# Attention: the fp16 high part of one chunk in five is rounded by VectorE instead of computed by ScalarE

**Profiler page.** How to read it: one execution, slowest core, us unless ns; L and a number is a source line. 1 busy time by engine, 2 the same in 40 slices (tenths; PEclk the granted TensorE clock), 3 DMA queues, 4 the chain that set the end, 5 groups by cost and what they waited for, 6 DMA issues and landing times. The chain is left out here.

```text
span 3764.3 us, 65598 instructions
## 1 busy us (share of the span) xinstructions
PE 3074.1 (82%) x22308; PEld 2314.6 (61%) x22309; DVE 1880.9 (50%) x4289; ACT 817.4 (22%) x1614; POOL 487.2 (13%) x252
## 2 busy tenths in 40 slices
PE   4999998789999999999995583957788878765786
PEld 3655654447778888788884462746556665554565
DVE  7677766751121111211116554255777787777342
ACT  1000001110010000110011241001545654452353
POOL 2010110000001010011104422010000000002222
PEclk7999999999999999999996695978889888885798
DMA  4011122001100000000002364010000000003665
GB/s 106 18 59 42 53 66 63 1 25 48 48 19 20 24 28 13 17 25 25 25 1 57 118 208 119 13 62 9 13 13 13 1 13 13 13 9 96 180 185 125
DMA packets 78471, 186.61 MB, mean 50 GB/s; under 512 B 8400, under 2 KB 49598, under 8 KB 75256
## 3 DMA queue, kind: packets, MB, share of 16 engines
q1 hardware_dynamic: 54902, 98.69, 8.3%
q10 hardware_dynamic: 13530, 50.47, 4.9%
q0 software_dynamic: 9888, 35.49, 4.0%
HBM read 138.33 MB, written 50.10 MB: 50 GB/s over the span
## 5 line engine op out<-in xcount | busy, mean ns | idle before, releaser
L1457 PE MATMUL ps<-whi,hT_hi 128*125 128x384 f16 (+1 forms) x1840 | 619.8, 337 | 25.8 <-DVEq L1243 13.1
L1458 PE MATMUL ps<-wlo,hT_hi 128*125 128x384 f16 (+1 forms) x1840 | 618.9, 336 | 0.0
L1459 PE MATMUL ps<-whi,hT_lo 128*125 128x384 f16 (+1 forms) x1840 | 618.5, 336 | 0.0
L1532 PE MATMUL ps<-y_hi,adj 125*125 125x384 f16 (+1 forms) x1500 | 496.3, 332 | 20.5 <-DVE y_lo L1022 20.5
L1533 PE MATMUL ps<-y_lo,adj 125*125 125x384 f16 (+1 forms) x1500 | 495.7, 331 | 0.0
L1033 DVE SCALAR_TENSOR_TENSOR acc<-ps,inv_cnt,acc 125x384 f32 (+1 forms) x180 | 115.2, 640 | 521.2 <-PE ps L1533 521.2
L438 POOL CAST whi<-wraw 128x2304 f16<-128x2304 f32 (+4 forms) x40 | 84.2, 2105 | 2239.8 <-PE ps L1459 2144.7
L1457 PEld LDWEIGHTS ps<-whi,hT_hi 128*125 (+1 forms) x1840 | 253.2, 138 | 95.8 <-issue 26.4
L1458 PEld LDWEIGHTS ps<-wlo,hT_hi 128*125 (+1 forms) x1840 | 253.3, 138 | 65.3 <-issue 0.6
L1459 PEld LDWEIGHTS ps<-whi,hT_lo 128*125 (+1 forms) x1840 | 252.9, 137 | 64.8
L774 ACT ACTIVATE p_hi<-ps 125x500 f16<-125x500 f32 x300 | 268.6, 1057 | 7.1 <-PE ps L1759 7.1
(11 more groups left out here) (279 smaller groups left out, 6382.8 us busy)
## 6 DMA issues: line engine op xcount, KB each, us to landing
wraw<-in_rel SPq DMA_DIRECT2D x6, 1568.0 KB, 6.9
wraw<-in_wi SPq DMA_DIRECT2D x8, 1152.0 KB, 5.7
w_raw<-in_wo SPq DMA_DIRECT2D x8, 1152.0 KB, 8.2
wraw<-in_w SPq DMA_DIRECT2D x8, 1152.0 KB, 6.0
w_raw<-in_w SPq DMA_DIRECT2D x8, 1152.0 KB, 8.4
wraw<-in_rel SPq DMA_DIRECT2D x6, 1344.0 KB, 6.2
wraw<-in_rel SPq DMA_DIRECT2D x6, 1152.0 KB, 5.6
token_rows<-packed_rows SPq DMA_DIRECT2D x20, 336.0 KB
```

Of the source, the lines that this page charges most:

```text
L1457: pe.matmul(p, xh, wh, start=first, stop=False)
L1458: pe.matmul(p, xh, wl, start=False, stop=False)
L1459: return pe.matmul(p, xl, wh, start=False, stop=last)
L1532: pe.matmul(ps[:TP, 2 + u, 0:Oc], x, ys_hi[:TP, s, 0:Oc], start=(s == 0), stop=False)
```

**Old kernel.**

| what | value |
|---|---|
| time, median of 3 runs (lowest to highest) | 3762.2 us (3759.28 to 3763.52) |
| profiled execution's own time | 3766.08 us |
| its span | 3764.3 us |
| PE busy | 3074.1 us (82%) |
| DVE busy | 1880.9 us (50%) |
| ACT busy | 817.4 us (22%) |
| POOL busy | 487.2 us (13%) |
| mean granted TensorE clock | 0.891 |

**Reference program.**

```python
scale = hd ** (-0.5)
...
attn = jax.nn.softmax(jnp.einsum('bhqd,bhkd->bhqk', q, k) * scale, axis=-1)
o = jnp.einsum('bhqk,bhkd->bqhd', attn, v).reshape(Bx, Nx, C)
```

**Change tried.** For the last chunk of each unit (kp = 4) ScalarE leaves out the fp16 exponential. VectorE waits for the fp32 one, copies it to fp16 into p_hi, waits for that copy, and then subtracts as before.

```diff
                             act.wait_ge(sem("s_full"), 5 * n + kp + 1)
-                            act.activation(p_hi[:TP, h2, 2 * kp:2 * kp + 2, 0:QC], p.rearrange("p (a b) -> p a b", b=QC),
-                                           ACT.Exp, scale=HD ** -0.5).then_inc(sem("p_high"), 1)
+                            if kp < 4:
+                                act.activation(p_hi[:TP, h2, 2 * kp:2 * kp + 2, 0:QC], p.rearrange("p (a b) -> p a b", b=QC),
+                                               ACT.Exp, scale=HD ** -0.5).then_inc(sem("p_high"), 1)
...
                         dve.wait_ge(sem("exp_done"), 5 * n + kp + 6)
+                        if kp == 4:
+                            dve.tensor_copy(p_hi[:TP, h2, 8:10, 0:QC],
+                                            p32[:TP, (5 * h2 + 4) % 4, :].rearrange("p (a b) -> p a b", b=QC)
+                                            ).then_inc(sem("p_rounded"), 1)
+                            dve.wait_ge(sem("p_rounded"), n + 1)
                         dve.tensor_tensor(p_lo[:TP, h2, 2 * kp:2 * kp + 2, 0:QC],
```

**Predicted.** ScalarE was taken to bound the attention loop before the change, VectorE after it in most units. Twelve units saving 6 us and 48 losing 2.4 us net about -3 us from 3762, giving 3759 us, range 3749 to 3771.

**Outcome.** About level: a run takes 0.33% less time than it did.

| | before | after |
|---|---|---|
| time, median of 7 runs (lowest to highest) | 3761.79 us (3756.97 to 3763.52) | 3749.2 us (3745.49 to 3754.46) |
| span of the profiled execution | 3764.3 us | 3752.6 us |
| ACT busy | 817.4 us | 794.7 us |
| DVE busy | 1880.9 us | 1893.8 us |
| first fp32 exponential to last scaling of the attention, starts | 2695.6 to 3347.7: 652.1 us | 2699.6 to 3337.8: 638.2 us |

The ratio is 0.9967, with a 95% interval of 0.9957 to 0.9977: the kernel became 12.6 us, a third of a per cent, faster. The attention stretch became 13.9 us shorter; the rest of the two spans differs by 2.2 us the other way.

The account below looks back on a forecast made before the run.

Parts of the forecast that it names:

- The likeliest case: Whole kernel: time stays within 0.2% of the old one, chance 0.55; the point forecast was 3759 us.
- the case that was given 0.22: Whole kernel: faster by over 0.2%, chance 0.22.
- a loop whose cost is hidden: VectorE's attention loop: should the cost of its turn be hidden, the kernel would end near 3750 us.
- ScalarE set the pace: Attention loop: ScalarE runs back to back, 4.80 us per unit; one exponential less makes it 4.32 us.
- VectorE would become the limit: Attention loop: with the copy and its wait added, VectorE limits at about 4.85 us per unit, just above the old 4.80.
- VectorE would need 4.85 us per unit: Attention loop: VectorE's own work of 4.3 us per unit plus 0.58 us added by the change.
- The copy with its wait: VectorE, last chunk of each unit: 0.42 us for copying 500 columns plus 0.16 us waiting for its own result.
- the subtraction: VectorE, attention loop: subtractions follow each other every 0.62 us, and five make 3.1 us per unit.
- The loop's turn: VectorE, attention loop: two reciprocal-multiply pairs take 1.38 us where the loop turns instead of 1.02, taken as loop cost, not a wait.
- the scaling: VectorE, each unit: two reciprocal-multiply pairs take 1.02 us, or 1.2 us on average with the loop's turn.
- The first two units of each pair of heads: Attention, no reciprocals between them: ScalarE still rules, 12 x 0.48 = 6 us saved; the other 48 units lose 2.4 us.
- The copy might take as long as a subtraction: VectorE's rounding copy, strongest way to slower: at 0.68 us a unit needs 5.1 us, and the kernel about 3771 us.

**Why the prediction was right and where it was off.**

The measured 3749.2 us lies just inside the low end of the range of 3749 to 3771 us. The likeliest case, a gain of 3 us to 3759 us with a chance of 0.55 for no change beyond 0.2%, did not come; a gain of 12.6 us did, in the case that was given 0.22. That the prediction also named 3750 us, for a loop whose cost is hidden, is chance: the loop's cost was not hidden (its turn shows as 0.34 us per two units), and other terms were cheaper.

- **ScalarE set the pace, and the change would take 0.48 us per unit (one head's block of 250 queries) from it: right.** With the VectorE copy left out two units took 8.64 us instead of 9.59, and the kernel 3740.3 us against 3764.2.
- **VectorE would become the limit: right, and this is the main cause of the outcome.** ScalarE's relief is 0.48 us per unit, 29 us for sixty units, but VectorE's own work stops the loop at 4.59 us, 0.21 us below the old 4.80, and the kernel gained 12.6 us. VectorE's waits for exponentials vanished from its steady units. Moving a second chunk made the unit 5.05 us and the kernel slower than before (3771.2 us); cheapening VectorE's loop made it faster (3739.5 us). Putting the exponential back beside the copy gave the old time (3761.6 us).
- **VectorE would need 4.85 us per unit: the term that failed.** It was 4.59 us in the first pair and about 4.5 to 4.7 us in the others. Two of its parts were too dear. The copy with its wait was put at 0.42 + 0.16 = 0.58 us. The copy's own 0.41 us was right, but the wait for its result adds only 0.03 to 0.04 us to that record, 0.45 us from start to start. The 0.16 us was read from a multiply inside the loop, and with that loop written out the multiply starts about 0.03 us after the end of the reciprocal too. And the subtraction was put at 0.62 us from start to start; in a block that never waits it is 0.59 us. The row that gave 0.62 held a wait: its last subtraction started at 2711.63 + 2.55 - 0.68 = 2713.50 us, just 0.96 us, two exponentials, ahead of the next one at 2714.46 us. Five subtractions make 0.15 us of the difference, the copy's wait 0.13 us. The loop's turn (0.34 us per two units in this pair) and the scaling (1.01 us) were right.
- **The first two units of each pair of heads would save 0.96 us, and the eight steady ones lose: off both ways.** The stretch from the first subtraction to the first of the third unit fell only from 10.27 to 9.88 us. One unit's 0.48 us shows; the other is eaten because the copy and the last subtraction follow the fourth subtraction after VectorE's 0.60 + 0.45 us instead of ScalarE's 0.96. The eight units behind them saved 2.0 us, from 36.77 to 34.78 us up to the last subtraction. That is 2.4 us in the first pair. Over all six pairs the time from the first to the last subtraction fell from 282.2 to 268.5 us, by 13.8 us, which is nearly all of the 13.9 us by which the attention stretch shrank; the tails behind the loops (last subtraction to last scaling) became 2.5 us shorter and the stretches between the pairs 2.4 us longer.
- **The copy might take as long as a subtraction, 0.68 us: it did not.** It took 414 ns on average, as the estimate of 0.42 us from a cast of 80 columns had it. The Trainium skill, page "VectorE: DVE Perf Modes", section "The perf-mode tier table (the rule you actually need)", lists an fp32 copy at two elements per cycle and an fp32 operation of two tensors at one. The trace agrees: 414 ns for the cast against 675 ns for the subtraction of the same 500 columns.

**What to carry to other kernels.**

When work moves from the engine that sets the pace to a neighbour, the gain is the difference between the old pace and the slower of two sums, the relieved engine's and the neighbour's. Here the neighbour's was the slower, so that sum has to be taken from rows in which the neighbour waits for nothing. A block that ends at the other engine's pace, or a small operation inside a loop, makes each term too dear, and here 0.03 us per subtraction and 0.13 us per copy decided between no change and a gain. Once the neighbour limits, look at its overhead first: writing its loop out brought as much again as moving the work.

**What the runs showed of the hardware that was not expected.**

- A VectorE operation that waits for the one before it on the same engine started 0.03 to 0.04 us after that one's end (cast at 2717.22 for 0.41 us, subtraction at 2717.67). One that waits for nothing starts about 0.08 us before that end (a multiply at 2718.57 for 0.28 us, the next reciprocal at 2718.77), so the wait costs about 0.12 us. The Trainium skill, page "VectorE: DVE Perf Modes", section "The DRAIN you can't avoid", measured that eight copies take the same time with a semaphore after each as with one after the last. For an operation that waits for the result just ahead of it, this trace shows that price.
- A multiply whose output row is given by a loop's register starts 0.30 to 0.31 us after the reciprocal it needs; with constants 0.19 us. In between, inside the loop, the sequencer runs a register operation of 57 ns. The turn of the loop costs 0.34 us in the first pair, and from 0.2 to 0.4 us in most iterations of the others; why it varies stays open.
- With the copy left out TensorE's granted clock, 1.00 in the loop, fell to a mean of 0.72 around the tail of the first pair, after TensorE had waited 2.21 us for VectorE. The gap between the starts of its value products went from 0.03 to about 0.05 us there, that is from the higher of its two levels (2.4 GHz) towards the lower (1.2 GHz). That tail grew by 1.27 us. The wait alone does not decide it: in the kernel before TensorE waited 2.67 to 2.69 us ahead of the last value products of every pair, and the clock fell in three tails (4.81 to 4.89 us) and stayed at 1.00 in three (3.46 to 3.47 us). What decides stays open.
